# A 3x3 depthwise convolution as 32x32 diagonal blocks on TensorE, and a projection in plain fp32, in a two-layer kernel

### What does this kernel compute?

```python
x_norm = layernorm(x, norm_g, norm_b)
x_proj, z = split(x_norm @ in_proj_W)                  # 256 -> 384 + 384
windows = window_partition(x_proj, 2)                  # 2x2 windows
y_ssm = 0.5 * (scan_fwd(windows) + scan_bwd(windows))  # 8 states each way, 4 steps, plus x * D
y_dw = depthwise_conv_3x3(x_proj, dw_kernel)           # one 3x3 filter for each of 384 channels
y_conv = gelu(y_dw @ pw_W)
alpha = sigmoid(gate)
y = (alpha * y_ssm + (1 - alpha) * y_conv) * silu(z) @ out_W
x_out = x + y
x = x_out + gelu(layernorm(x_out) @ fuse_W1 + fuse_b1) @ fuse_W2 + fuse_b2
```

### Which lines change?

The convolution's diagonal weights are cut into 32x32 blocks: each matmul reads 32 partitions of the input and writes 32 partitions of the output, the block of channel block cb and quarter i going to output quarter (i + cb) mod 4, and the rows of the pointwise weight are loaded in that order. One tap is 12 such matmuls, for the three channel blocks in three banks. The input projection and the states' projection are two fp32 matmuls each (one for each half of the 256 channels) in place of six in fp32r; the differences that DVE took for the low halves are gone. The mixing factor goes into the scale of the activation that writes the states' input, so the mix in the back is a plain addition, written to PSUM. The gelu stays in its bank. The last state of a tile moves from SBUF to a PSUM bank. The bias fuse_b2 is added by a matmul of 2 rows and no longer by POOL. The bias of the halo rows is computed once, ahead of the loop. The four orders are new. Cut to its core:

```diff
+    dtb0 dtb1 dtb2 dtb3 yt0- yt1- yt2- z0 z1 z2 out0- conv0a conv1a out1- conv2a conv0b conv0c conv1c conv2c
+    xnt0+ xnt1+ xnth+ pw0 pw1 h2t0- h2t1- proj+ pw2 w10- w11- w12- w13- inx0+ inx1+ inx2+ w20- dtf0+ w21- dtf1+
+    dtf2+ dtf3+ bct+ xk0+ inx3+ inx4+ x1t0- x1t1- inx5+ xk1+ fg0- xk2+ v0- v1-
...
+STATE_BANK_BEFORE = {0: 12 - CHAINS, 1: 15 - CHAINS, 2: 14 - CHAINS, 15: 13}
 PIECES = 3
 RING = 4
+QUARTERS = 4
+CONV_PARTS = ["conv2a", "conv0b", "conv2c"]
...
-            return psS[q % STATE_BANKS][:, 0:INNER] if q < CHAINS - 1 else dec[:, q % RING, 0, :]
+            return psS[q % STATE_BANKS if q < CHAINS - 1 else 1][:, 0:INNER]
...
-                        outs, src = bank[:, 0:TOK // 2 + W], [x[:, :, dr, :] for x in xnt]
-                        wts = [x[:, :, cb * P:(cb + 1) * P] for x in in_w]
+                        outs, src = bank[:, 0:TOK // 2 + W], xnt[:, :, dr, :]
+                        wts = in_w[:, :, cb * P:(cb + 1) * P]
                     else:
                         outs = bank[:, :].rearrange("p (h n) -> p h n", h=2)
-                        src = [x[:, :, :, 0:TOK // 2] for x in xnt]
+                        src = xnt[:, :, :, 0:TOK // 2]
                         c0 = INNER + int(i or 0) * P
-                        wts = xproj_w if kind == "proj" else [x[:, :, c0:c0 + P] for x in in_w]
+                        wts = xproj_w if kind == "proj" else in_w[:, :, c0:c0 + P]
                     if job in ("proj", "inx0"):
-                        pe.wait_ge(split_ok, SPLIT_JOBS * (f + 1))
-                    for n, (a, b) in enumerate(((0, 0), (0, 1), (1, 0))):
-                        for kb in range(KB):
-                            mm = pe.matmul(outs, wts[a][:, kb, :], src[b][:, kb],
-                                           start=n == 0 and kb == 0, stop=n == 2 and kb == KB - 1)
+                        pe.wait_ge(front_out, front_job(f, "xnth"))
+                    for kb in range(KB):
+                        mm = pe.matmul(outs, wts[:, kb, :], src[:, kb], start=kb == 0, stop=kb == KB - 1)
                 elif kind == "bct":
                     pe.wait_ge(front_out, front_job(f, "proj"))
                     for t in range(T):
                         mm = turn(bank[:, t * P:(t + 1) * P], proj_sb[:, t * P:(t + 1) * P])
                 elif kind == "conv":
-                    cb, dy = int(i), "abc".index(step[-1])
+                    if step.endswith("a"):
+                        pe.sem_inc(conv_begun, 1)
+                    if step == "conv0a":
+                        pe.wait_ge(front_out, front_job(f, "inx5"))
+                        pe.sem_inc(conv_begun, 1)
+                    if step not in CONV_PARTS:
+                        return
+                    dy = CONV_PARTS.index(step)
                     for dx in range(3):
-                        mm = pe.matmul(bank[:, :].rearrange("p (r w) -> p r w", r=ROWS), conv_w[:, cb, 3 * dy + dx, :],
-                                       xp[:, cb, dy:dy + ROWS, dx:dx + W],
-                                       start=dy == 0 and dx == 0, stop=dy == 2 and dx == 2)
-                    if dy < 2:
...
-                        return
+                        for cb in range(CB):
+                            out = psF[front_bank(f, f"conv{cb}")][:, :].rearrange("p (r w) -> p r w", r=ROWS)
+                            for i in range(QUARTERS):
+                                r0, o0 = CK * i, CK * ((i + cb) % QUARTERS)
+                                mm = pe.matmul(out[o0:o0 + CK], conv_w[r0:r0 + CK, cb, 3 * dy + dx, :],
+                                               xp[r0:r0 + CK, cb, dy:dy + ROWS, dx:dx + W],
+                                               start=dy == 0 and dx == 0, stop=dy == 2 and dx == 2)
+                    if dy == 2:
+                        mm.then_inc(front_full, CB)
+                    return
...
-                            mm = pe.matmul(bank[:, t * C:(t + 1) * C], hid[:, fb, t4 * P:(t4 + 1) * P],
-                                           w2[:, fb, :], start=fb == 0, stop=fb == 2 * KB - 1)
+                            pe.matmul(bank[:, t * C:(t + 1) * C], hid[:, fb, t4 * P:(t4 + 1) * P],
+                                      w2[:, fb, :], start=fb == 0, stop=False)
+                        mm = pe.matmul(bank[:, t * C:(t + 1) * C], two[:, :], b2_row, start=False, stop=True)
...
-                                         bias=in_bias[:, cb:cb + 1])
+                                         scale=mix[:, 0, cb:cb + 1], bias=mixed_bias[:, cb:cb + 1])
...
-                    cb = int(job[-1])
-                    if not (exact(f) and f == 0 and cb < 2):
-                        act.wait_ge(r_ok, CB * f + cb - 1)
-                    last = nc.scalar.activation(gel[:, cb % 2, :], bank[:, :], ACT.Gelu)
+                    last = nc.scalar.activation(bank[:, :], bank[:, :], ACT.Gelu)
...
-                        pool.wait_ge(norm2_ok, tile + 1)
-                        for t in range(T):
-                            last = nc.gpsimd.tensor_tensor(xb[:, t, :], xb[:, t, :], b2_bc[:, :], ALU.add)
-                        last.then_inc(bias2_ok, 1)
...
-                elif step.startswith("xnt"):
-
-                    bank = psF[front_bank(f, step)]
-                    dve.wait_ge(front_out, front_job(f, step))
-                    if step == "xnth":
-                        src, at = bank[:, 0:KB * P].rearrange("p (kb h n) -> p kb h n", kb=KB, h=2), slice(TOK // 2, None)
-                        hi, lo = (x[:, :, :, at] for x in xnt)
-                    else:
-                        src = bank[:, :].rearrange("p (h n) -> p h n", h=2)
-                        hi, lo = (x[:, int(step[-1]), :, 0:TOK // 2] for x in xnt)
-                    nc.vector.tensor_tensor(lo, src, hi.bitcast(F32), ALU.subtract).then_inc(split_ok, 1)
...
+                    gel = psF[front_bank(f, step)]
                     dve.wait_ge(front_out, front_job(f, step))
                     dve.wait_ge(skip_ok, CB * f + CB)
-                    nc.vector.scalar_tensor_tensor(r_sb[:, cb, :], gel[:, cb % 2, :], mix[:, 1, cb:cb + 1],
+                    nc.vector.scalar_tensor_tensor(r_sb[:, cb, :], gel[:, :], mix[:, 1, cb:cb + 1],
                                                    r_sb[:, cb, :], ALU.mult, ALU.add).then_inc(r_ok, 1)
...
-                    nc.vector.scalar_tensor_tensor(y_ch[:, i, :], bank[:, :], mix[:, 0, i:i + 1], r_sb[:, i, :],
-                                                   ALU.mult, ALU.add).then_inc(y_half, 1)
+                    nc.vector.tensor_tensor(bank[:, :], bank[:, :], r_sb[:, i, :], ALU.add).then_inc(y_half, 1)
                     dve.wait_ge(y_half, CB * g + i + 1)
-                    nc.vector.tensor_tensor(y_ch[:, i, :], y_ch[:, i, :], q_sb[:, i, :],
+                    nc.vector.tensor_tensor(y_ch[:, i, :], bank[:, :], q_sb[:, i, :],
                                             ALU.mult).then_inc(back_dve, 1)
```

More of the change, by code:

```diff
@@ L44 @@
+    dtf2+ dtf3+ bct+ xk0+ inx3+ inx4+ x1t0- x1t1- inx5+ xk1+ fg0- xk2+ v0- v1-
 """.split()
 ACT_ORDER = """
[L46 to L49, removed]
+    dtb0 dtb1 dtb2 dtb3 exp1 exp2 ln1_std+ z0 z1 z2 exp3 ln1_norm+ exp4 ln2_std- exp5 conv0c conv1c conv2c xnt0+
@@ L50 @@
+    exp6 xnt1+ ln2_norm- xnth+ exp7 pw0 pw1 exp8 h2t0- h2t1- proj+ exp9 pw2 w10- w11- exp10 w12- w13- exp11
+    inx0+ inx1+ inx2+ exp12 exp13 dtf0+ dtf1+ dtf2+ dtf3+ bct+ exp14 xk0+ inx3+ inx4+ x1t0- x1t1- inx5+ exp15
+    xk1+ fg0- xk2+ exp0+ v0- v1-
 """.split()
 DVE_ORDER = """
-    st0 yt0- yt1- st1 yt2- st2 st3 st4 ln1_stats+ st5 st6 st7 st8 ln1_mean+ st9 out0- out1- st10 st11 ln2_stats-
-    ln2_mean- st12 ln2_rstd- st13 st14 ln2_shift- st15 ln1_rstd+ st16 st17 ln1_shift+ st18 st19 st20 st21 st22
@@ L54 @@
-    st23 st24 st25 st26 st27 xnt0+ st28 pw0 st29 xnt1+ xnth+ st30 st31 st32 st33 st34 st35 st36 st37 st38 st39
-    w20- st40 st41 st42 st43 st44 w21- st45 pw1 st46 pw2 fg0- st47 gd_mul+ v0- gd_sum+ v1-
+    st0 ln1_stats+ yt0- ln1_mean+ st1 yt1- st2 yt2- st3 st4 ln1_rstd+ st5 st6 ln1_shift+ out0- st7 st8 out1- st9
+    ln2_stats- ln2_mean- st10 st11 st12 st13 st14 ln2_rstd- st15 ln2_shift- st16 st17 st18 st19 st20 st21 st22
+    pw0 st23 st24 st25 pw1 st26 st27 st28 st29 pw2 st30 st31 st32 st33 st34 st35 w20- st36 st37 st38 st39 st40
@@ L56 @@
+    w21- st41 st42 st43 st44 gd_mul+ gd_sum+ st45 fg0- st46 v0- st47 v1-
 """.split()
 POOL_ORDER = """
-    umb0 arg2 umb1 arg3 acc0 arg4 acc1 umb2 umb3 arg5 acc2 arg6 acc3 arg7 acc4 arg8 acc5 arg9 acc6 arg10 acc7
-    arg11 b2- acc8 arg12 acc9 arg13 acc10 arg14 acc11 arg15 acc12 acc13 arg0+ umf0+ umf1+ umf2+ acc14 umf3+
-    acc15 arg1+
+    umb0 arg2 arg3 umb1 acc0 arg4 acc1 umb2 arg5 umb3 acc2 arg6 acc3 arg7 acc4 arg8 acc5 arg9 acc6 arg10 acc7
+    arg11 acc8 arg12 acc9 arg13 acc10 arg14 acc11 arg15 acc12 arg0+ acc13 arg1+ umf0+ umf1+ umf2+ umf3+ acc14
@@ L61 @@
+    acc15
 """.split()
@@ L88 @@
 BY_DVE = ("yt", "out", "w2", "fg", "v")
```

(89 more changed lines are left out.)

25 lines of the change are left out of this document (3 added, 22 removed).

### Where does the old version spend its time?

How to read it: one execution, slowest core, us unless ns; L and a number is a source line. 1 busy time by engine, 2 the same in 40 slices (tenths; PEclk the granted TensorE clock), 3 DMA queues, 4 the chain that set the end, 5 groups by cost and what they waited for, 6 DMA issues and landing times. The chain is left out here.

```text
span 5086.6 us, 77085 instructions
## 1 busy us (share of the span) xinstructions
PE 4825.7 (95%) x18688; PEld 3306.6 (65%) x18688; DVE 4204.1 (83%) x7698; ACT 3468.0 (68%) x5994; POOL 3890.2 (76%) x3601
## 2 busy tenths in 40 slices
PE   4899999999999999999999969999999999999999
PEld 3465655556555555655556537887888788877787
DVE  2999999899999999899999947777777777777775
ACT  3778878787887878778787825555555555555555
POOL 1888888888888889888888927766666666666666
PEclk7899999999999999999999979999999999999999
DMA  2010110101011010111101040003000300030000
GB/s 71 11 45 26 38 38 30 45 30 42 28 34 41 30 45 28 36 37 34 41 30 45 20 137 12 21 20 111 21 20 20 112 21 20 20 111 21 20 20 17
DMA packets 139189, 197.10 MB, mean 39 GB/s; under 512 B 18180, under 2 KB 106344, under 8 KB 138600
## 3 DMA queue, kind: packets, MB, share of 16 engines
q1 hardware_dynamic: 138856, 193.88, 12.1%
HBM read 114.15 MB, written 79.69 MB: 38 GB/s over the span
## 5 line engine op out<-in xcount | busy, mean ns | idle before, releaser
L1259 POOL TENSOR_TENSOR pl<-probs,ph 128x512 fp32r<-128x512 f32 x1024 | 1322.8, 1292 | 650.6 <-ACT probs L1464 327.2
L719 POOL TENSOR_TENSOR dec<-dt,rates 128x384 f32<-128x384 f32 x1536 | 1555.9, 1042 | 257.9 <-ACT dt L611 226.8
L1462 ACT ACTIVATE ph<-ps_s 128x512 fp32r<-128x512 f32 x1024 | 613.6, 599 | 909.2 <-PE ps_s L1352 905.9
L1474 DVE TENSOR_REDUCE part_max<-ps_m 128x1 f32<-128x512 f32 x1024 | 687.9, 688 | 396.9 <-PE ps_m L1335 396.9
L1361 PE MATMUL ps_o<-ph,vh 128*128 128x512 f32 x2048 | 813.2, 397 | 18.1 <-ACT o_ch L1448 13.6
L1361 PE MATMUL ps_o<-ph,vl 128*128 128x512 f32 x2048 | 807.1, 394 | 0.0
L459 PE MATMUL psF<-xp,conv_w 128*128 128x512 f32 x1728 | 757.2, 592 | 0.0
L1503 DVE TENSOR_TENSOR ps_a<-probs,ps_a 128x512 f32<-128x512 f32 x992 | 681.5, 687 | 40.8 <-ACT probs L1464 35.3
L732 POOL TENSOR_TENSOR y_tok<-y_tok,dec 128x384 f32<-128x384 f32 x512 | 523.5, 1022 | 192.8 <-DVE dec L906 192.2
L1369 PE MATMUL ps_o<-pl,vh 128*128 128x512 f32 x2048 | 635.4, 391 | 0.0
L1464 ACT ACTIVATE probs<-ps_s 128x512 f32<-128x512 f32 x1024 | 606.7, 592 | 2.8 <-issue 2.8
(11 more groups left out here) (167 smaller groups left out, 8286.0 us busy)
## 6 DMA issues: line engine op xcount, KB each, us to landing
values_d<-hid SPq DMA_DIRECT2D x64, 512.0 KB, 4.3
xf<-in_x_dram SPq DMA_DIRECT2D x128, 128.0 KB
xb<-in_x_dram SPq DMA_DIRECT2D x128, 128.0 KB
residual_d<-xb SPq DMA_DIRECT2D x32, 512.0 KB, 2.6
vh<-values_d SPq DMA_DIRECT2D x32, 512.0 KB, 6.8
vl<-values_d SPq DMA_DIRECT2D x32, 512.0 KB, 8.2
res<-residual_d SPq DMA_DIRECT2D x32, 512.0 KB, 3.3
out_dram<-res SPq DMA_DIRECT2D x128, 128.0 KB
```

The source lines that it names most:

```text
L719: last = nc.gpsimd.tensor_tensor(dec[:, q % RING, j - 1, :], dt[:, d, token_of(d, j), :], rates[:, d, n, :], ALU.mult)
L1259: nc.gpsimd.tensor_tensor(pl[:, m % DEPTH, :], probs[:, m % DEPTH, :], ph[:, m % DEPTH, :].bitcast(F32), ALU.subtract).then_inc(pl_ok, 1)
L1462: nc.scalar.activation(ph[:, m % DEPTH, :], ps_s[m % 2][:, :], ACT.Exp).then_inc(ph_ok, 1)
L1474: nc.vector.tensor_reduce(part_max[:, qt, kc:kc + 1], ps_m[r % 2][:, :], AX.X, ALU.max).then_inc(max_out, 1)
```

### How fast was the old version?

| | before |
|---|---|
| median of 3 runs | 5093.89 us (5092.53 to 5103.51) |
| the profiled execution | 5088.48 us |
| its span | 5086.6 us |
| PE busy | 4825.7 us (95%) |
| DVE busy | 4204.1 us (83%) |
| ACT busy | 3468.0 us (68%) |
| POOL busy | 3890.2 us (76%) |
| mean granted TensorE clock | 0.96 |

### What did the forecast say?

TensorE, the limit in layer 0, falls to about 72 us a tile; VectorE's 76 with waits then makes 81 instead of 88.9. Over 31 tiles 7.9 us each gives 245 us: 4850 us predicted, range 4770 to 5060.

### Did it help?

The kernel now needs 2.9% less time.

The changed kernel took 4952.28 us (median of 4 runs, 4945.49 to 4956.74) beside 5093.21 us for the kernel before on the same chip: a ratio of 0.9711 with a 95% interval of 0.9698 to 0.9724, 141 us faster. The forecast was 4850 us.

A forecast was written before the change was run, and what follows sets the result against it.

The forecast's parts named there:

- The side: Whole kernel: chance 0.74 of faster by over 0.2%, 0.04 of within 0.2%, 0.22 of slower by over 0.2%.
- The convolution: Layer 0, TensorE: twelve blocks of a tap run side by side, 7.9 us a tile instead of 23.7, 15.8 less.
- The rival: Convolution: a block's two passes overlap only with the neighbour's, 47 us, TensorE about 111 a tile, 5780 us; slower overall 0.22.
- VectorE's own work: Layer 0: without differences, slow last-state operands and some halo-bias and gelu-mix time, 82.5 becomes about 76 us a tile.
- TensorE's total: Layer 0: with convolution, projection and bias matmuls counted, about 72 us a tile, no longer the limit.
- The projection in plain fp32: TensorE: four fp32 passes for each product at the convolution's pace, 11.8 us a tile against 12.4, about even.
- the size of the waits: Layer 0: VectorE, GpSimd and ScalarE are tied by waits, so a tile takes about 81 us, not VectorE's 76.

### Why the forecast had the right side and too large a gain

What was forecast: the convolution in blocks frees TensorE, which goes from 86 to about 72 us a tile; VectorE, relieved to 76 us, then sets the end with 5 us of waits; 81 us a tile, 245 us of gain. Measured were 84.4 us a tile and 141 us. The side was right, and so was TensorE's relief; the waits and the clock were not foreseen at their size.

**The main cause of the gain** is that TensorE and VectorE were relieved in one change. With everything changed but the convolution left at 128x128 the kernel took 5337.4 us, 385 us more than the changed kernel and more than the kernel before. With the blocks and the new orders alone, and VectorE's work, the fp32r halves and the bias as before, it took 5148.7 us, 196 us more than the changed kernel, and again more than the kernel before. TensorE and VectorE stood at 86.0 and 82.3 us of a tile of 88.9 us, so the relief of either can carry a tile only as far as the other engine allows. Neither run is a pure relief of one engine. Without the blocks the rest of the change costs TensorE 5.2 us a tile (91.2 against 86.0), as it takes over work from VectorE and GpSimd. With the blocks but VectorE's old work, TensorE waited 6.8 us a tile for operations of VectorE whose place in the new order was not tuned. So that both are needed is shown for this change as it was made; what each would be worth with orders of its own is argued from the busy times.

**The convolution: right.** In blocks it was to fall from 23.7 to 7.9 us a tile and took 8.4 us; 216 records start one every 36 ns. The rival, that the two passes of a small fp32 matmul follow each other in the same block and hold up all the others (47 us a tile), is refuted by that. Of VectorE's own work the forecast was right too: 76 us a tile forecast, 75.3 measured; the mix of the gelu went from 925 to 748 ns when its input stayed in PSUM. GpSimd, forecast at about 73 us, came to 69.2.

**TensorE's total: too small.** 72 us were forecast and 79.6 measured. The projection in plain fp32 was taken as even, 11.8 us in place of 12.4, at the pace of the convolution before; it took 15.7 us. Its pace at the full clock was as forecast: twelve passes of 320 columns took 3.39 us from 1173.8 us on (0.28 each; 0.27 were assumed). Where the clock was partly at its low level, eight took 4.45 us from 1192.8 us on (0.56 each). The forecast had held the granted clock at its 0.96, and it was 0.90. A stretch at a mean of 0.90 spends a fifth of its time at 0.50, 17 us of a tile, against 7 us at 0.96. If TensorE was busy in all of those, the work at full clock is 79.6 - 8.4 = 71 us after and 86.0 - 3.6 = 82 us before. By this estimate the clock accounts for 8.4 - 3.6 = 4.8 us of the missing 7.6 us, and the other 2.8 us are work that fell by 11 us and not by 14.

**The step that failed is the size of the waits.** The forecast set the tile at VectorE's 76 us plus 5 us. VectorE idled 9.1 us a tile, 2.5 us more than before the change and 4.1 more than forecast; that is more than the whole gap of 3.4 us between 81 and 84.4, and VectorE's 0.7 us less of work is what makes up for the rest. The idle time lies at the turn, where one tile hands over to the next: TensorE computes the step sizes in eight pairs of matmuls, ScalarE reads them, loads a table and takes exponentials, GpSimd multiplies, and VectorE waits for their results. From 500 to 2600 us of the trace VectorE idled 8.8 us a tile, 7.8 of them around these pairs. Leaving out the eight bias matmuls in the pairs cut VectorE's idle time from 9.1 to 4.4 us and the time by 154.5 us, to 4797.8 us. Taking six of nine taps off the convolution, 5.6 us of TensorE in the middle of the tile, gave 57 us, and 3.8 us less of VectorE's work 58 us. (Of these 3.8 us only 2.5 were left, as another operation of VectorE became slower.) So a forecast from the busiest engine's total, with a round allowance for waits, missed the chain between tiles.

**What stays open** is how much of the turn belongs to the clock. It falls to 0.50 in the chain after an idle gap of 2.54 us on TensorE, and the rate matmuls there take 1.65 us in place of 0.91. The kernel without bias matmuls had both less work and a higher clock (0.94), and no run held one of the two. The traces narrow it down. Of the 25 tiles between 500 and 2600 us of the changed kernel, 8 had the last four of the eight pairs wholly at the full clock: the pairs took 4.53 us, VectorE idled 6.6 us in the tile, and the next tile followed after 83.4 us. In 15 tiles over 2 us of the pairs fell at the low clock: 6.5 us, 10.2 us and 86.6 us. In 12 of those 15 the loop, which handles two tiles a pass, also went back just before the pairs, and in none of the 8, so the two costs aren't told apart. In the kernel without the bias matmuls 13 tiles had these matmuls wholly at the full clock, with 3.0 us of idle time and 79.1 us to the next tile. So with these matmuls at the full clock on both sides, leaving out the biases was still worth 83.4 - 79.1 = 4.3 us a tile; the clock in the rest of these tiles isn't held by this comparison.

The new orders and the plain fp32 projection were not undone by themselves either; the 196 us are the sum of plain fp32, PSUM operands, and the bias and the mixing factor moved. VectorE's relief was not run in the old orders with the old convolution.

### What carries over to other kernels?

When two engines stand within five per cent of each other, price a change by both: here the half of the change that relieves TensorE and the half that relieves VectorE each left the kernel slower than before, and both together gained 141 us. When the limit goes from one engine's total to a chain of several, count the idle time of the next engine where tiles hand over, and take work out of that chain first: a microsecond of matmuls left out there was worth about one, in the middle of the tile a third. Taking work off an engine can also shift its operations against another's, and slow them. And matmuls packed side by side over several banks, as the three of the convolution here, need all of them free at once, so the orders of the other engines must change with them: in the old orders TensorE stood idle 10 us in front of each packed convolution.

### What did the runs show of the hardware?

- Matmuls of 32x32 blocks in plain fp32 overlap although each is two records: 216 of them in 8.36 us, at the full clock, where 54 records with 128x128 weights took 23.7 us.
- A matmul of two rows is dear beside its columns. In the changed kernel, at the full clock, a pair of rate matmul and bias matmul starts every 1.21 us. In the kernel that leaves the bias out one rate matmul took 0.91 us and three took 2.20 us, so one starts every 0.65 us ((2.20 - 0.91) / 2). The bias of 384 columns cost about 0.56 us, more than the 0.44 us of an fp32 pass of 512 columns.
- GpSimd became faster when VectorE's operands moved to PSUM. These are its groups from 1100 to 1989 us, with all operands as before (blocks and new orders), then in the changed kernel:

```profile
L727 POOL TENSOR_TENSOR u<-dt,x_win 128x384 f32<-128x384 f32 x77 | 98.0, 1287 | 24.5 <-ACT dt L628 24.5
```

```profile
L718 POOL TENSOR_TENSOR u<-dt,x_win 128x384 f32<-128x384 f32 x86 | 84.8, 1001 | 62.2 <-ACT dt L622 49.2 <-ACT x_win L641 13.0
```

The same multiplication took 1287 ns with the old operands and 1001 ns with the new (1180 ns in the kernel before). The Trainium skill states a lock between the two engines, on the page SBUF — State Buffer, section SBUF: two separate sides: a VectorE operation with two SBUF inputs and a GpSimd operation that reads SBUF exclude each other. The traces agree in direction: in the kernel before, an operation of the last state with both inputs in SBUF took 1179 ns where the same one with an input in PSUM took 609 ns, and GpSimd's mean fell when such operations were gone. VectorE's update of y_tok with two SBUF inputs (u and y_tok) took 688 ns in the changed kernel. It took 1202 ns in the one with less VectorE work, where a multiplication of GpSimd ran beside every one of them from 500 to 2500 us; in the changed kernel one ran beside half of them.
